# A two-layer graph network block on one core: gather table stored node by node, earlier reloads, and the first dense tile's one-hots made inside the second convolution

## The diff under test

The table's rows change their order: row 3n + r instead of row 3125r + n, so that a store writes one piece of 1536 bytes for each node, where it wrote three of 512. A gather still fetches rows of 512 bytes. The reloads are issued behind the first five stores instead of behind fifteen, the records first. The one-hots of the first dense tile are made one at a time between steps 10 to 23 of the second convolution on VectorE; the buffers that they and GpSimd's iotas need are moved to the front of the region, and GpSimd waits for an earlier step. The same is done to the order of rows in the branch that is not taken here.

```diff
-        y_table = nc.dram_tensor("y_table", (R * N, F), F32).ap()
+        y_table = nc.dram_tensor("y_table", (N * R, F), F32).ap()
...
+        place_f = cut([ROWS, P])
+        place_again = cut([RANKS, PLACES, 2], F16)
+        records = slots_in.bitcast(F16).rearrange("p (t g) -> p t g", g=FIELDS * KEYS)
+        place_typ = [None, cut([RANKS, TILES, KEYS], F16), cut([RANKS, TILES, KEYS], F16)]
+        hots = [cut([RANKS, 5, PLACES * w], F16) for w in SPLIT]
+        HOTS_FREED = FREED + -(-(P + PLACES + TILES * KEYS + 5 * PLACES * KEYS // 2) * 4 // (N * 2))
+        assert HOTS_FREED <= 2 * SLOTS + 1
...
+                    if between and isinstance(i, int) and i > DTRIPS - 1 - tail:
+                        between(i, k)
...
-            with eng.Fori(peeled, DTRIPS - 1) as i:
+            with eng.Fori(peeled, DTRIPS - tail) as i:
                 trip(i)
-            trip(DTRIPS - 1, last=True)
+            for i in range(DTRIPS - tail, DTRIPS):
+                trip(i, last=(i == DTRIPS - 1))
...
-                            y_table.rearrange("(r n) f -> n r f", r=R)[bass.ds((i * SLOTS + k) * P, P), :, :],
-                            y_slot[:, k, :].rearrange("p (r f) -> p r f", r=R)).then_inc(y_stored[k], 16)
-                with sp.Fori(0, DTRIPS - 2) as i:
-                    store_rows(i)
+                            y_table.rearrange("(n r) f -> n (r f)", r=R)[bass.ds((i * SLOTS + k) * P, P), :],
+                            y_slot[:, k, :]).then_inc(y_stored[k], 16)
+                store_rows(0)
                 sp.wait_ge(sums2_ready, FREED)
                 sp.wait_ge(rows_saved, 48)
                 sp.wait_ge(slots_saved, 16)
+                sp.dma_start(slots_in, slots_dram).then_inc(L1_IN, 16)
                 sp.dma_start(rows_in, rows_dram).then_inc(L1_IN, 16)
                 sp.dma_start(scales_in, scales_dram).then_inc(L1_IN, 16)
-                sp.dma_start(slots_in, slots_dram).then_inc(L1_IN, 16)
                 for k, v in enumerate((gamma, beta, run_mean, run_var)):
                     sp.dma_start(bn[:, k, :], v.rearrange("(a f) -> a f", a=1).partition_broadcast(P)).then_inc(BN_IN, 16)
-                for i in (DTRIPS - 2, DTRIPS - 1):
+                with sp.Fori(1, DTRIPS) as i:
                     store_rows(i)
...
-                pool.wait_ge(sums2_ready, nth(DTRIPS, SLOTS - 1))
+                pool.wait_ge(sums2_ready, HOTS_FREED)
...
-            V.scalar_tensor_tensor(out=rel_row, in0=typ_n, scalar=float(N), in1=src_n, op0=ALU.mult, op1=ALU.add)
+            V.scalar_tensor_tensor(out=rel_row, in0=src_n, scalar=float(R), in1=typ_n, op0=ALU.mult, op1=ALU.add)
...
-                pipeline(dve, second_conv)
-                dve.wait_ge(L1_IN, 16 * 3)
-                dst_typ = records[:, :, KEYS:2 * KEYS]
-                for r in (1, 2):
-                    step(V.tensor_scalar(place_typ[r], dst_typ, -float(r * TYPE_STEP), None, ALU.add))
...
+                def less_type(r):
+                    step(V.tensor_scalar(place_typ[r], records[:, :, KEYS:2 * KEYS], -float(r * TYPE_STEP), None, ALU.add))
+                def one_hot(q, h, n, fresh=False):
                     w, at = SPLIT[h], h * SPLIT[0]
                     t = one(q * 2 + 1)
                     hot = lambda v: hots[h][:, v, :].rearrange("p (g n c) -> p g n c", n=PLACES, c=2)
                     col = lambda f: by_place(records[:, t, f * KEYS + at:f * KEYS + at + w], w // 2)
                     typ = lambda r: by_place(place_typ[r][:, t, at:at + w], w // 2)
-                    return hot, col, typ, every_place(place_again, w // 2)
-                def one_hots_between(q, h, fresh, fill):
-                    hot, col, typ, places = hot_maker(q, h)
-                    if not fresh:
-                        dve.wait_ge(block_built, q * KEYS + (h * SPLIT[0] + SPLIT[h] - KEYS))
-                    V.tensor_tensor(hot(4), places, typ(1), ALU.is_equal).then_inc(hot1_step, 1)
-                    fill(0)
-                    V.tensor_tensor(hot(0), places, col(0), ALU.is_equal)
-                    fill(1)
-                    dve.wait_ge(hot1_step, q * 4 + (2 * h + 1))
-                    V.tensor_tensor(hot(3), hot(4), col(2), ALU.mult).then_inc(hot1_step, 1)
-                    fill(2)
-                    V.tensor_tensor(hot(1), places, col(1), ALU.is_equal)
-                    fill(3)
-                    V.tensor_tensor(hot(2), places, typ(2), ALU.is_equal)
-                    fill(4)
-                    dve.wait_ge(hot1_step, q * 4 + (2 * h + 2))
-                    V.tensor_tensor(hot(4), hot(4), col(3), ALU.mult).then_inc(hots_made[h], 1)
-                    fill(5)
+                    places = every_place(place_again, w // 2)
+                    if n == 0:
+                        if not fresh:
+                            dve.wait_ge(block_built, q * KEYS + (at + w - KEYS))
+                        V.tensor_tensor(hot(4), places, typ(1), ALU.is_equal).then_inc(hot1_step, 1)
+                    if n == 1:
+                        V.tensor_tensor(hot(0), places, col(0), ALU.is_equal)
+                    if n == 2:
+                        dve.wait_ge(hot1_step, q * 4 + (2 * h + 1))
+                        V.tensor_tensor(hot(3), hot(4), col(2), ALU.mult).then_inc(hot1_step, 1)
+                    if n == 3:
+                        V.tensor_tensor(hot(1), places, col(1), ALU.is_equal)
+                    if n == 4:
+                        V.tensor_tensor(hot(2), places, typ(2), ALU.is_equal)
+                    if n == 5:
+                        dve.wait_ge(hot1_step, q * 4 + (2 * h + 2))
+                        V.tensor_tensor(hot(4), hot(4), col(3), ALU.mult).then_inc(hots_made[h], 1)
+                def first_hots(i, k):
+                    if i == 2 and k == 0:
+                        dve.wait_ge(L1_IN, 16 * 3)
+                        dve.wait_ge(place_made, 2)
+                        less_type(1)
+                    if i == 2 and k == 1:
+                        less_type(2)
+                    if i == 2 and k >= 2:
+                        one_hot(0, 0, k - 2, fresh=True)
+                    if i == 3 and k < 3:
+                        one_hot(0, 0, k + 3)
+                    if i == 3 and k >= 3:
+                        one_hot(0, 1, k - 3, fresh=True)
+                    if i == 4 and k < 4:
+                        one_hot(0, 1, k + 2)
+                pipeline(dve, second_conv, tail=3, between=first_hots)
+                def one_hots_between(q, h, fill):
+                    for n in range(6):
+                        one_hot(q, h, n)
+                        fill(n)
...
-                dve.wait_ge(place_made, 2)
-                one_hots_between(0, 0, True, nothing)
-                one_hots_between(0, 1, True, lambda part: destinations(0, 0, part))
+                for part in range(6):
+                    destinations(0, 0, part)
```

More of the change, by code:

```diff
@@ L236, in gnn_block @@
         dst_t = cut([ROWS, 2, J * P])
-        place_f = cut([ROWS, P])
-        place_again = cut([RANKS, PLACES, 2], F16)
         z_t = cut([P, 2, F])
         result = cut([P, TILES, F])
-        records = slots_in.bitcast(F16).rearrange("p (t g) -> p t g", g=FIELDS * KEYS)
-        place_typ = [None, cut([RANKS, TILES, KEYS], F16), cut([RANKS, TILES, KEYS], F16)]
-        hots = [cut([RANKS, 5, PLACES * w], F16) for w in SPLIT]
         x1_self = cut([P, 2, F])
@@ L420, in conv_bank, with pipeline @@
             return bank(k + 1, a, b)
-        def pipeline(eng, step, peeled=1):
+        def pipeline(eng, step, peeled=1, tail=1, between=None):
             def trip(i, first=False, last=False):
@@ L536, in _ @@
                         sp.dma_start(
-                            y_table.rearrange("(r n) f -> n r f", r=R)[bass.ds((i * SLOTS + k) * P, P), :, :],
-                            g_y_sb[:, one(i * SLOTS + k), :].rearrange(
-                                "p a (r f) -> p (a r) f", r=R)).then_inc(any_y_stored[k], 16)
+                            y_table.rearrange("(n r) f -> n (r f)", r=R)[bass.ds((i * SLOTS + k) * P, P), :],
+                            g_y_sb[:, one(i * SLOTS + k), :].rearrange("p a f -> p (a f)")).then_inc(any_y_stored[k], 16)
                 sp.wait_ge(any_normed, 2)
@@ L1109, in second_conv @@
                                         ALU.mult).then_inc(x1_pairs, 1)
-                pipeline(dve, second_conv)
-                dve.wait_ge(L1_IN, 16 * 3)
-                dst_typ = records[:, :, KEYS:2 * KEYS]
-                for r in (1, 2):
-                    step(V.tensor_scalar(place_typ[r], dst_typ, -float(r * TYPE_STEP), None, ALU.add))
-                def hot_maker(q, h):
+                def less_type(r):
+                    step(V.tensor_scalar(place_typ[r], records[:, :, KEYS:2 * KEYS], -float(r * TYPE_STEP), None, ALU.add))
+                def one_hot(q, h, n, fresh=False):
                     w, at = SPLIT[h], h * SPLIT[0]
@@ L1224, in pair @@
```

(12 more changed lines are left out.)

## What the kernel has to compute

```python
def _mean_agg(h, src, dst, deg_inv):
    return segment_sum(h[src], dst, num_segments=3125) * deg_inv[:, None]

def _sage_conv(h, src, dst, deg_inv, W_self, W_neigh, b):
    return h @ W_self + _mean_agg(h, src, dst, deg_inv) @ W_neigh + b

# L0: two such convolutions, 128 -> 150 -> 128, relu between them
x = layernorm(x + L0(x))                      # x is (3125, 128) float32, 53125 edges

# L1: one of three matrices W[r] for each edge, by its type
msgs = sum over r of (x[src] @ W[r].T) * (edge_type == r)   # for r == 1 times (edge_weight + 1) / 2
y = segment_sum(msgs, dst, num_segments=3125) + x
y = relu((y - running_mean) * rsqrt(running_var + eps) * gamma + beta)
x = layernorm(x + y)
```

## The kernel as it stood

| | |
|---|---|
| time, median of 3 runs | 819.58 us |
| profiled execution, time / span | 818.74 us / 817.0 us |
| busy: PE / DVE / ACT / POOL | 619.5 / 600.0 / 351.4 / 284.2 us |
| chain that ended last: POOL gathers (L601) / issue | 30% / 15% of the span |
| gathers (L601): 234, first and last start | 479.4 and 801.8 us |
| idle time before gathers | 83.4 us, of it 82.8 behind issue |
| table stores (L492): 25, first and last issue | 394.9 and 471.4 us |
| TensorE at L1580, waiting for gathered rows | 42.6 us in 9 waits |

### Profiler output for the unedited kernel

How to read it: one execution, slowest core, us unless ns; L and a number is a source line. 1 busy time by engine, 2 the same in 40 slices (tenths; PEclk the granted TensorE clock), 3 DMA queues, 4 the chain that set the end, 5 groups by cost and what they waited for, 6 DMA issues and landing times.

```text
span 817.0 us, 18716 instructions
## 1 busy us (share of the span) xinstructions
PE 619.5 (76%) x5603; PEld 566.4 (69%) x5603; DVE 600.0 (73%) x1382; ACT 351.4 (43%) x1189; POOL 284.2 (35%) x295
## 2 busy tenths in 40 slices
PE   0053266566658999999999963999889988989953
PEld 0031255465557999998999753998889988988843
DVE  4899899799995566665666697387976877787641
ACT  4100011288885233233333452566557655657520
POOL 3442000000000000000000048777777777777772
PEclk9996566566776999999999987999999999999985
DMA  4400000000000000000113311112111111211120
GB/s 100 57 6 3 35 0 0 33 0 0 0 0 1 2 1 0 0 2 10 38 54 97 95 54 42 53 53 56 52 56 50 51 54 52 58 53 47 55 64 25
DMA packets 36883, 28.75 MB, mean 35 GB/s; under 512 B 14376, under 2 KB 32603, under 8 KB 36843
## 3 DMA queue, kind: packets, MB, share of 16 engines
q0 software_dynamic: 8512, 15.84, 7.0%
q1 hardware_dynamic: 23579, 12.08, 5.3%
q10 hardware_dynamic: 4752, 0.33, 0.5%
HBM read 20.48 MB, written 7.76 MB: 35 GB/s over the span
## 4 chain that ended last, share of the span: by engine, by line
PE 31%; POOL 30%; DVE 16%; issue 15%; DMA 2%; ACT 2%; SPq 1%; DVEq 1%; ACTq 0%; POOLq 0%; PEldq 0%
POOL big L601 30%; PE ps L1459 9%; PE ps L1501 8%; PE ps L1444 4%; DVE pairs L1000 4%; DVE big L971 2%; DVE big L977 2%; PE ps L1512 2%; PE ps L1482 1%; PE ps L1483 1%; DVE big L914 1%; ACT big L639 1%; ACT big L652 1%; PE ps L1580 1%; DMA y_table<-features 1%
## 5 line engine op out<-in xcount | busy, mean ns | idle before, releaser
L652 ACT ACTIVATE big<-ps 125x125 f32<-125x125 f32 (+4 forms) x811 | 251.8, 374 | 80.2 <-PE ps L1444 22.9
L601 POOL DMA_INDIRECT big<-y_table,big x234 | 252.3, 1078 | 83.4 <-issue 82.8
L548 POOL IOTA big<- 128x256 f16 (+4 forms) x6 | 4.7, 797 | 395.9 <-PE ps L1501 395.5
L1558 PE MATMUL ps<-big,x_sb 125*128 125x125 f32 x600 | 116.3, 276 | 0.0
L652 ACT ACTIVATE slots<-ps 128x104 f32 (+2 forms) x75 | 22.4, 298 | 179.7 <-PE ps L1424 116.6
L1000 DVE TENSOR_TENSOR pairs<-slots 128x1792 bf16<-128x1792 f16 (+1 forms) x100 | 95.0, 1017 | 6.2 <-PE ps L1444 3.8
L1580 PE MATMUL ps<-big 128*125 128x128 f32 x468 | 63.6, 301 | 42.6 <-DMA big<-y_table,big 42.6
L1444 PE MATMUL ps<-pairs 128*128 128x125 bf16 x625 | 64.2, 276 | 39.5 <-DVE pairs L1000 21.3
L1558 PEld LDWEIGHTS ps<-big,x_sb 125*128 125x128 f32 x600 | 90.6, 191 | 3.6
L1580 PEld LDWEIGHTS ps<-big 128*125 128x125 f32 x468 | 61.6, 214 | 44.1 <-issue 36.2
L1542 PE MATMUL ps<-big 128*128 128x250 f16 x312 | 86.8, 282 | 6.7 <-DVE big L1144 6.7
(11 more groups left out here) (222 smaller groups left out, 1040.4 us busy)
## 6 DMA issues: line engine op xcount, KB each, us to landing
y_table<-features SPq DMA_DIRECT2D x25, 187.5 KB
big<-y_table,big POOLq DMA_INDIRECT x234
x_sb<-in_x SPq DMA_DIRECT2D x1, 1562.5 KB
out<-big SPq DMA_DIRECT2D x12, 125.0 KB
slots_dram<-slots SPq DMA_DIRECT2D x1, 650.0 KB, 3.0
big<-slots_dram SPq DMA_DIRECT2D x1, 650.0 KB, 7.4
scales_dram<-big SPq DMA_DIRECT2D x2, 225.0 KB, 2.8
big<-scales_dram SPq DMA_DIRECT2D x1, 450.0 KB, 4.9
```

The lines of the kernel that those rows point to most:

```text
L601: pool.indirect_dma_start(out=feat_t[:, u, j * F:(j + 1) * F], out_offset=None, in_=y_table, in_offset=bass.IndirectOffsetOnAxis(ap=idx_t[ ...
L652: copy = lambda o, a: nc.scalar.activation(o, a, ACT.Copy)
L1558: mm(ps[:, FULL:FULL + P], x1_self[:, u, :] if last else x_sb[:, b, :], a1[:, at, :], start=first, stop=last).then_inc(block_used, 1)
```

## On the chip

Change in run time: -0.3%.

The changed kernel takes 815.26 us (median of 22 runs, 811.84 to 818.38), the kernel before 818.06 us (median of 22 runs taken beside them). The ratio is 0.997, interval 0.9957 to 0.9983: faster by 1.4 to 3.5 us. The forecast was 814.6 us and about 5 us of gain.

What follows compares the result with a forecast made beforehand. The prediction took GpSimd's 234 back-to-back gathers to bound the kernel's end. From 819.6 us it took 3.7 for the store and 1.8 for the gathers, and added 0.5 for the convolution: 814.6 us, range 810 to 818.5.

Steps and rivals of the forecast that it cites:

- What bounds the end: From 479.4 us to the end the kernel waits for GpSimd's 234 back-to-back gathers; their start and duration count.
- TensorE's earlier start: In the gather stage, TensorE waits 42.6 us for landings, so starting its dense work earlier gains nothing.
- The store: Before the first gather, the table's last store lands in 3.1 us instead of 6.83; gathers start about 3.7 us earlier.
- The gathers: At the start of the gathers, the first five no longer meet one-hots: 5 x 0.35, about 1.8 us gained.
- The price in the convolution: Second convolution: one-hots of 1.09 us enter steps where VectorE idles 0.88 us; about 0.5 us lost at the last tile.
- A gain of over 0.5%: Whole kernel: faster by over 0.5%, chance 0.60; within 0.5% had 0.32, slower 0.08.

## Review

### Why the forecast had the direction and missed the size of the gain

**Where the gain came from.** The kernel became 1.4 to 3.5 us faster because the first dense tile's one-hots no longer run on VectorE while GpSimd issues the gathers of its first tile: those 18 gathers take 26.4 to 26.8 us in the three profiles with early one-hots and whole stores, 28.9 and 29.1 us in the two without. With that part of the change alone (and the earlier reloads that it needs, which were not tried by themselves) the ratio was 0.997, interval 0.9952 to 0.9989, the same as for the whole change. With the new row order alone it was 0.9998, interval 0.998 to 1.0016.

**What bounds the end.** The forecast said that GpSimd's gathers set the end, and that TensorE's earlier start would gain nothing. Right: the 234 gathers run back to back in every profile, and after the change TensorE waits longer for gathered rows, 50.5 us instead of 42.6.

**The store, the term that was mis-sized.** The forecast let the last store land in about 3.1 us instead of 6.83, some 0.3 us of it for the stores just before it, and took 3.7 us of gain from it. It landed in 6.22 us. The step that failed was to price the store by a transfer of 128 rows, which had landed in 2.8 us, as if the size of the pieces were the difference, and to allow 0.3 us for the line in front. A store that finds the queue empty lands in 3.22 us with large pieces and in 3.35 us with small ones, so 3.1 was nearly right for such a store, and the pieces are worth 0.1 us to it. The rest of the 6.22 us, 3.0 us, is waiting: the last four stores are issued 1.0 to 1.2 us apart and their bytes move for 2.1 us each. They move that long because of the number of rows. A store of 125 rows keeps about five of the sixteen DMA engines busy (a share of 0.32 to 0.33 while the stores move with pieces of 1536 bytes, 0.32 to 0.36 with pieces of 512). Two runs show it. With each store issued as 120 and 5 rows its bytes moved in 0.94 us, the line was gone, and the stretch from first store issue to last landing fell from 82.8 to 79.5 us; with 115 and 10 rows, as many transfers, they moved in 1.91 us and it stayed at 82.4. The Trainium skill, DMA: Bandwidth & Descriptors, section Why a DMA increments its semaphore by 16 and not by 1, says that a transfer is spread over the largest number of engines up to 16 that divides its outer size; that is 5 for 125 and for 115 and 15 for 120. This case agrees: the share is 0.31 to 0.41 of sixteen engines with 115 and 10 rows and 0.62 to 0.65 with 120 and 5, gaps between the stores included. The trace's counts of semaphore updates by transfers, 6 for each store of 125 rows and 22 for each pair of 120 and 5, fit one for each of 5 engines, or of 15 and 5, and one more for each transfer.

**The gathers.** The forecast was 1.8 us, all of it in the first five gathers. The three profiles with early one-hots and whole stores have 322.6, 322.2 and 321.4 us for all gathers, the two with late one-hots 323.3 and 324.1: 1.7 us less on average. The size is right, the place is not: the first five gained nothing (7.7 to 8.6 us from the first start to the sixth in those three profiles, 7.7 and 8.1 us in the two), since some of them now meet the second dense tile's one-hots, at up to 1.70 us each. In the first tile's 18 gathers together 2.3 us went; about half of that came back at the next tiles, where gathers fell differently against the one-hots.

**The price in the convolution.** The forecast was 0.5 us. None showed: from first to last store issue it is 76.53 us before, 76.54 after. (A second profile of the changed kernel has 77.3 us, and so has the one with the row order alone; in both the granted clock was 0.5 in the last steps.) Each one-hot uses up the time in which VectorE waited. The six larger ones stretch a step from 3.48 to 3.52 us, the smaller ones let it fall to 3.39 at first, and the drift is over before the last tile.

**The sum.** With 0.6 for the store, 1.7 for the gathers and nothing for the price it is 2.3 us, inside the measured interval. The time lay in the range because the range was wide, not because the store was understood, and that 814.6 and 815.26 us lie so close is luck: the 819.58 us from which the forecast counted, a median of three runs, was 1.5 us above the 818.06 us of 22 runs, and hid most of a gain that was forecast at 5.0 us and measured at 2.8. A gain of over 0.5%, held the likeliest at 0.60, did not come; it was 0.3%. Single profiles differ by more than that for other reasons: the stores start at 393.6 and 396.8 us in two profiles of the same changed kernel, and the last 36 matmuls take 5.65 and 6.70 us in them, according to when the granted clock rises from 0.5 (1.2 GHz) to 1.0 (2.4 GHz).

**What it left.** With the stores, the first load and the last store split into 120 and 5 rows, and two of the gathered rows' matrices between one-hots instead of three, the same computation takes 799.44 us, ratio 0.9765 to the kernel before (0.9741 to 0.9789).

### What to carry to other kernels

Before pricing a transfer by another row of the profile, compare their outer sizes and the DMA share while they run: a share of 0.32 that stays put whatever the pieces are is a transfer on five engines, and cutting 125 rows into 120 and 5 let its bytes move in 0.94 us instead of 2.13. Where transfers are issued closer together than each of them moves, price the line and not the single landing: here 3.0 of 6.22 us. Where GpSimd issues gathers beside a repeating pattern on VectorE, compare the two periods: here a pattern a little longer than a gather (1.38 us against 1.25) cost the difference, and one a little shorter (1.12) cost some gathers 0.75 us or more. Take the order of magnitude of a small gain from several profiles, since one profile's early stages and clock can move by 3 us with nothing changed.

### What the runs showed of the hardware that was not expected

- Gathers issued by GpSimd fall into step with VectorE's float16 one-hots (two operands in SBUF): every 1.63 us beside a pattern of 1.63 us, every 1.38 beside 1.38, where an undisturbed gather comes every 1.25 us. Beside a pattern of 1.12 us they keep no step: most come every 1.25 us, one or two a tile after about 2.0. The float32 matrices alone (`TENSOR_SCALAR`, 125 elements) hardly delay them: with the one-hots left out from the third dense tile on, the gathers took 298.0 us, at 0.95 + 0.30 each nearly throughout from there on. What the two engines share is not shown by these runs.
- A store of 192,000 bytes from 125 partitions costs nearly the same in 125 pieces of 1536 bytes as in 375 of 512: its bytes move in 2.13 us against 2.23, and from first store issue to last landing 25 stores take 82.8 us against 83.4. Issued as 120 and 5 rows the bytes move in 0.94 us, and the stretch is 79.5 us.
